# First attention layer of a two-layer kernel: the softmax-times-values work regrouped into three visits on odd beats, projections and the output product on even beats

## The chip, the cores and the metric

The kernel runs on one core of a Trainium2 chip. The metric is the device time of one execution in microseconds (us), lower is better. A core has TensorE (PE, matmuls), VectorE (DVE), ScalarE (ACT), GpSimd (POOL) and a DMA-issuing engine (SP). The engines run their own streams in order and meet through semaphores.

## The reference: what is computed

Two transformer layers over 8 batches of 512 tokens by 128 features, 16 heads of 8 features, all in float32. The change touches only the attention of the first layer, which is causal:

```
h = layernorm(x) * (1 + ca) + sa
q, k, v = h @ Wq + bq, h @ Wk + bk, h @ Wv + bv
scores = q k^T / sqrt(8), masked above the diagonal
ctx = softmax(scores) v
x = x + ga * (ctx @ Wo + bo)
```

After it come a mixture of experts (layer 0), a second attention with a linear bias, and a spiking feed-forward (layer 1).

## The kernel before

**Tiling.** A batch is 512 tokens, a group is 4 heads of one batch, so there are 4 groups in a batch and 32 in the layer. Scores are held transposed (keys on the partitions, queries along the columns), with q and k each in three bf16 parts side by side in `QP` and `KP`. Key tiles kt = 0 to 3 have 128 keys each; the causal mask leaves 512, 384, 256 and 128 query columns of them.

**Beats.** The order of all engines is written by hand in `attention_phase` as a loop over beats. A group has 6 beats (`BPG`), a batch 24. In this text beat 0 to 5 means the place in a group; "beat 14 of a batch" counts from the batch's start. Each engine runs the same loop and takes from each beat its own share. TensorE does in each beat, in this order (lines 800 to 829):

- M: `max_score`, a first pass over the scores of a group that comes 11 beats later, for the row maxima. A mask product and the score products go to a buffer `Mb` of two slots, and VectorE reduces each (L947, L951). A slot is refilled only when the reduction two before it is done. Beats 1, 2 and 5 of a group carry the longest reductions (128x1024), beat 0 the shortest.
- out: `out_proj` of the batch before, 4 float32 products into `Mb`, in one beat of a batch.
- S: `key_score`, the scores of the current group, into a ring `Sb` of three slots of 512 columns. Beats 0 to 3 fill two slots each (written S(0) to S(3), with a first and a second slot), beats 4 and 5 one each. ScalarE takes the exponential of each (L872). TensorE fills a slot when ScalarE has read what was put three slots earlier: `pe.wait_ge(s["s_read"], n - 2)` in `open_S`.
- the transposed maxima of a later group (L662), in beat 2, also through the ring `Sb`, read by ScalarE (L857) and sent by DMA into `QP`.
- V: `values`, exp(scores) times values in float32, 4 heads in 4 column strips at once (L766), added up in one bank `Ob`. Which pieces come in which beat stands in the table `CHUNKS`: beat 5 has kt 0, columns 0 to 256, then in the next group's beats 0, 1 and 2 the other half of kt 0, kt 1 (384 columns), and kt 3 with kt 2 (128 and 256 columns).
- fills: the layer norm's transposes (L392), and the projections q, k (L404) and v (L401) of later batches, each into one slot of `Sb`, at the beats of a batch that `LN_AT`, `Q_AT`, `K_AT` and `V_AT` name.

ScalarE follows in the same order, and copies `Ob` out (`read_O`, L900) once the last piece is there. The first piece of the next group (kt 0) waits for that copy (`oev`). GpSimd zeroes the triangle above the diagonal (L1057), makes the negated maxima (L490 to L493, `shifts`, beat 1), splits q and k in bf16 parts (L432 to L436, `split`), and prepares the output weights. `split` of q comes two beats after `Q_AT`. SP issues the DMAs.

```
        BPG = 6 if causal else 8
        LEAD = 11 if causal else LEAD1
...
                if n >= 3:
                    pe.wait_ge(s["s_read"], n - 2)
                return Sb[:, n % 3, :]
...
                    if kt == 0 and lo == 0:
                        if G > 0:
                            pe.wait_ge(s["oev"], G)
```

Of the kernel before, what the change touches and what calls it, by code (L numbers as in the profile page):

```python
# [512 lines left out]
def attention_phase(nc, dram, sb, layer):  # L513

    causal = layer == 0
# [3 lines left out]
    with ExitStack() as ctx:  # L519
# [13 lines left out]
        def bank(name, n=1):  # L533
# [11 lines left out]
        ALLG = NBATCH * GROUPS  # L545

        BPG = 6 if causal else 8
# [4 lines left out]
        SHIFT = 0.0 if causal else ALIBI_SHIFT  # L552

        LN_AT, Q_AT, K_AT, V_AT, RECIP_AT, CTX_AT, OUT_AT = (
            (14, 17, 20, 6, 9, 17, 19) if causal else (24, 26, 28, 8, 10, 20, 22))
        WEIGHTS_AT = 21 if causal else OUT_AT + 3

        CHUNKS = ({5: ((0, 0, 256),), 6: ((0, 256, 512),), 7: ((1, 128, 512),), 8: ((3, 384, 512), (2, 256, 512))}
                  if causal else
                  {6: ((0, 0, 256), (0, 256, 512)), 7: ((1, 0, 256),), 8: ((1, 256, 512),), 9: ((2, 0, 256),),  # L560
                   10: ((2, 256, 512),), 11: ((3, 0, 256),), 12: ((3, 256, 512),)})
        NCH = sum(len(c) for c in CHUNKS.values())
        OEV_AT = max(CHUNKS)
        END = BEATS + OEV_AT - BPG + 1

        NEXT_FILLS = {(6, 16): "eln", (6, 20): "elog", (7, 10): "erw"} if causal else {(6, 20): "sln"}

        EARLY = {0: "ln", 2: "q", 5: "k"} if causal else {0: "ln", 3: "q", 6: "k"}
        FIRST = 2

        UNITS = 3 if causal else 4
        UNIT_OF = {0: 0, 1: 1, 3: 1, 2: 2} if causal else {0: 0, 1: 1, 2: 2, 3: 3}
        CH_DONE = (2, 4, 5) if causal else (2, 4, 6, 8)

        def slots_S(beat):

            if not 0 <= beat < BEATS:
                return []
            G, t = divmod(beat, BPG)
            if causal and t >= 4:  # L580
                return [("exp", G, t, t - 4)]
            return [("exp", G, t, 0), ("exp", G, t, 1)]

        def fills(beat):

            out = []
            if (beat + 4) % BPG == 0 and 0 <= (beat + 4) // BPG < ALLG:
                out.append(("max", (beat + 4) // BPG))
            n, at = divmod(beat, BPB)
            if beat in EARLY:  # L590
                out.append((EARLY[beat], 1))
            for name, when, lead in (("ln", LN_AT, 2), ("q", Q_AT, 2), ("k", K_AT, 2), ("v", V_AT, 1)):
                if at == when and (FIRST if lead == 2 else 1) <= n + lead <= last_b:
                    out.append((name, n + lead))
            if (n, at) in NEXT_FILLS:
                out.append((NEXT_FILLS[(n, at)], 0))
            return out

        def chunks(beat):

            return [(beat - off) // BPG for off in CHUNKS if (beat - off) % BPG == 0 and 0 <= (beat - off) // BPG < ALLG], \
                   [off for off in CHUNKS if (beat - off) % BPG == 0 and 0 <= (beat - off) // BPG < ALLG]

# [31 lines left out]
        def _(pe):  # L635
# [104 lines left out]
            def values(G, off):  # L740

                b = G // GROUPS
                for kt, lo, hi in CHUNKS[off]:
                    pe.wait_ge(s["diag"], UNITS * G + UNIT_OF[kt] + 1)
# [84 lines left out]
        def _(a):  # L829
# [30 lines left out]
            def exp(G, t, c):  # L860
                src = filled(("exp", G, t, c))
                if not causal:
                    kt, a0 = t // 2, t % 2
                    if a0 == 0 and c == 0 and G > 0:
                        a.wait_ge(s["pv"], NCH * (G - 1) + CH_DONE[kt])
                    dst = E[:, kt, 2 * a0 + c, :]
                else:
                    if t % 2 == 0 and c == 0 and G > 1:
                        a.wait_ge(s["pv"], NCH * (G - 2) + CH_DONE[t // 2])
                    dst = (E0[:, G % 2, 2 * t + c, :] if t < 2 else  # L870
                           E13[:, G % 2, 2 * (t - 2) + c, :] if t < 4 else E2[:, G % 2, c, :])
                nc.scalar.activation(dst, src, ACT.Exp).then_inc(s["s_read"], 1)  # L872
# [21 lines left out]
            def read_O(G):  # L894
                b, g = divmod(G, GROUPS)
                a.wait_ge(s["pv"], NCH * (G + 1))
                if g == 0 and b > 0:
                    a.wait_ge(s["gath"], 16 * b)
                    a.wait_ge(s["compact"], 16 * b)
                nc.scalar.activation(Oev[:, g, :], Ob[:, 0, :], ACT.Copy).then_inc(s["oev"], 1)  # L900

            for beat in range(START, END):
                for _, G, t, c in slots_S(beat):
                    exp(G, t, c)
                tops = [name for name in fills(beat) if name[0] == "max"]
                if causal:
                    for name in tops:
                        shift_rows(name[1])
                G, off = divmod(beat - OEV_AT, BPG)
                if off == 0 and 0 <= G < ALLG:  # L910
                    read_O(G)
                if causal and beat % BPB == 12 and 1 <= beat // BPB <= 3:
                    w, src = ((sb["w_raw"]["w1"], "w1"), (sb["w_raw"]["w3"], "w3"), (sb["w2"], "w2"))[beat // BPB - 1]
                    a.dma_start(w[:], dram[src]).then_inc(sb["experts_loaded"], 16)
                if causal and divmod(beat, BPB) == (4, 12):
                    a.wait_ge(sb["experts_loaded"], 48)
                    nc.scalar.activation(sb["hi"]["w3"][:], sb["w_raw"]["w3"][:], ACT.Copy).then_inc(ex["hi3"], 1)
                if causal and divmod(beat, BPB) == (7, 1):
                    route_exp(nc, a, sb, ex, 0)
                for name in fills(beat):  # L920
                    if name[0] == "max":
                        if not causal:
                            shift_rows(name[1])
                    elif name[0] == "ln":
                        read_hT(name[1])
                    elif name[0] == "v":
                        read_v(name[1])
                    elif name[0][0] == "e":
                        start_experts(name[0])
                    elif name[0] == "sln":  # L930
                        start_spikes()
                    else:
                        read_qk(*name)
# [85 lines left out]
        def _(p):  # L1019
# [41 lines left out]
            for beat in range(START, END + 2):  # L1061
# [11 lines left out]
                if not causal and beat == 0:  # L1073
                    xb = sb["x"][:, last_b * SEQ:]
                    p.wait_ge(ex["t1"], NBATCH)
                    p.tensor_tensor(xb, xb, sb["ctxT"][:], ALU.add).then_inc(ex["xup"], 1)
                if EARLY.get(beat) in ("q", "k"):
                    split(EARLY[beat], 1)
                if at == LN_AT - 4 and 2 <= n + 2 <= last_b:
# [20 lines left out]
                if not causal and at == CTX_AT - 2 and 1 <= n <= last_b:  # L1100
                    finish_context(p, sb, s, n - 1)
                if at == WEIGHTS_AT % BPB and 0 <= n - WEIGHTS_AT // BPB <= last_b:
                    if n == WEIGHTS_AT // BPB:
                        p.wait_ge(sb["gates_ready" if causal else "gates_late"], 16)
                    finish_weights(p, sb, s, layer, n - WEIGHTS_AT // BPB)

# [988 lines left out]
```

## Time and profile before

| | us |
|---|---|
| median of 3 runs | 1028.89 |
| lowest and highest | 1027.29, 1029.31 |
| the profiled execution, its own time | 1028.94 |
| its span in the trace | 1027.2 |
| the first attention layer in the trace | from about 25 to 314 |

A row of the trace's timeline gives start, length, engine, line, operation and a count of merged instructions; in brackets stands how long the engine had been idle and what released it. A float32 matmul is two records, so that a piece of four heads shows as x8. Busy time of TensorE overlaps itself, since matmuls are pipelined; the distance between the starts of two rows is what one takes from the stream.

### The profile page before, as it was taken

Reading aid. Unit: us, or ns where it says so; the run is one execution under the profiler, and the core shown is the slowest. Engines: PE = TensorE matmul, PEld = TensorE weight load, DVE = VectorE, ACT = ScalarE, POOL = GpSimd, SP = SyncE. Lnnn points to the kernel's source line nnn. Section 1 sums busy time; section 2 is a strip of 40 time slices with the busy share of each in tenths; the row PEclk is TensorE's granted clock in tenths of the full one; section 3 lists DMA queues with packets and bytes.
Section 4 is the critical chain, followed back from the end, with each engine's and each line's share of the span. In section 5 each row is a group of like instructions: output and inputs, shape, how many; then the busy total and the mean of one; then the engine's idle time right before and its main releaser. Section 6 shows DMA issues by size and latency. Waiting matters only on the chain. (4 is left out here: it accounts for less than half of the span.)

```text
span 1027.2 us, 23002 instructions
## 1 busy us (share of the span) xinstructions
PE 931.0 (91%) x8664; PEld 513.0 (50%) x8664; DVE 776.5 (76%) x1319; ACT 747.8 (73%) x1380; POOL 541.3 (53%) x755
## 2 busy tenths in 40 slices
PE   4789989889888999999999799999999999989896
PEld 3234343343436888888888533333333333333575
DVE  4778878878864776767777678979788898994476
ACT  2388878878786566666665488888888888889663
POOL 4376766677632121322111078687777869666343
PEclk8599999999999999999999999999999999999999
DMA  7323332221104522425233021211202021100011
GB/s 181 96 74 121 114 104 78 74 76 50 51 26 124 167 82 74 114 90 148 61 106 96 20 84 30 59 35 53 75 14 77 13 84 35 56 13 14 25 32 52
DMA packets 63598, 73.91 MB, mean 72 GB/s; under 512 B 14136, under 2 KB 46008, under 8 KB 63104
## 3 DMA queue, kind: packets, MB, share of 16 engines
q1 hardware_dynamic: 62336, 69.23, 23.5%
q10 hardware_dynamic: 1152, 3.21, 1.0%
q8 instruction: 69, 1.13, 0.5%
q14 instruction: 41, 0.34, 0.1%
HBM read 39.24 MB, written 2.77 MB: 41 GB/s over the span
## 5 line engine op out<-in xcount | busy, mean ns | idle before, releaser
L872 ACT ACTIVATE at_E<-at_Sb 128x512 f32<-128x512 f32 x832 | 440.9, 597 | 75.7 <-PE at_Sb L718 70.2
L944 DVE TENSOR_REDUCE mx<-at_Mb 128x2 f32<-128x1024 f32 x242 | 280.6, 1216 | 40.3 <-PE at_Mb L681 39.1
L718 PE MATMUL at_Sb<-QP,KP 64*128 64x512 bf16 (+3 forms) x1024 | 202.3, 342 | 16.7 <-ACT full_k L419 7.1
L766 PE MATMUL at_Ob<-at_E,VP 128*32 128x256 f32 (+2 forms) x2816 | 204.5, 371 | 2.2 <-POOL at_E L1046 1.0
L1046 POOL TENSOR_TENSOR at_E<-at_E,factor 128x512 f32<-128x512 f32 x128 | 162.3, 1273 | 65.3 <-ACT at_E L872 55.7
L681 PE MATMUL at_Mb<-KP,QP 62*128 62x512 bf16 x996 | 169.7, 348 | 8.5 <-DVE mx L944 6.5
L947 DVE TENSOR_REDUCE mx<-at_Mb 128x2 f32<-128x768 f32 (+1 forms) x128 | 136.7, 1085 | 52.9 <-PE at_Mb L681 51.8
L1057 POOL TENSOR_SCALAR_AFFINE_SELECT at_E<-at_E 128x512 f32<-128x512 f32 x128 | 80.0, 645 | 71.8 <-ACT at_E L872 71.8
L718 PEld LDWEIGHTS at_Sb<-QP,KP 64*128 64x128 bf16 x1024 | 73.5, 95 | 82.6 <-ACT at_E L872 37.9
L766 PEld LDWEIGHTS at_Ob<-at_E,VP 128*32 128x32 f32 x2816 | 58.2, 108 | 88.1 <-issue 65.6
L1498 DVE TENSOR_TENSOR ex_hh<-ex_R,ex_th 128x512 f32<-128x512 f32 x88 | 64.6, 734 | 49.4 <-ACT ex_th L1435 48.7
L1435 ACT ACTIVATE ex_th<-ex_z 128x512 f32<-128x512 f32 x88 | 55.6, 631 | 63.5 <-DVE ex_z L1488 62.2
L1488 DVE SCALAR_TENSOR_TENSOR ex_z<-ex_Ab,columns,ex_up 128x512 f32<-128x512 f32 (+1 forms) x104 | 77.6, 747 | 29.2 <-ACT ex_up L1420 26.2
L1603 PEld LDWEIGHTS ex_Yb<-ex_w,ex_hh 128*128 128x128 f32 x704 | 91.1, 191 | 14.3 <-DVE ex_hh L1498 7.9
L681 PEld LDWEIGHTS at_Mb<-KP,QP 62*128 62x128 bf16 x996 | 51.2, 95 | 92.9 <-DVE mx L944 43.5
L1603 PE MATMUL ex_Yb<-ex_w,ex_hh 128*128 128x128 f32 x704 | 93.7, 276 | 3.7 <-DVE ex_hh L1498 3.6
L1420 ACT ACTIVATE ex_up<-ex_Bb,columns 128x512 f32<-128x512 f32 x96 | 65.2, 679 | 22.8 <-PE ex_Bb L1587 21.2
L1178 POOL TENSOR_TENSOR ex_rstd<-ex_ve,mhalf 128x4 f32<-128x4 f32 x8 | 8.2, 1020 | 128.0 <-DVE ex_ve L1172 128.0
L951 DVE TENSOR_REDUCE mx<-at_Mb 128x4 f32<-128x1024 f32 x64 | 58.9, 950 | 1.8 <-PE at_Mb L681 1.6
L766 PE MATMUL at_Ob<-at_E,VD 128*32 128x128 f32 (+1 forms) x1024 | 59.9, 329 | 0.0
L1585 PE MATMUL ex_Ab<-ex_h_hi,ex_w_hi 128*128 128x512 f32 x104 | 50.3, 483 | 3.0 <-PEq L519 1.3
L900 ACT ACTIVATE Oev<-at_Ob 128x512 f32<-128x512 f32 x64 | 38.2, 597 | 7.3 <-PE at_Ob L766 7.3
(213 smaller groups left out, 1441.8 us busy)
## 6 DMA issues: line engine op xcount, KB each, us to landing
QP<-q SPq DMA_DIRECT2D x96, 128.0 KB, 2.4
KP<-k SPq DMA_DIRECT2D x91, 128.0 KB, 2.4
ex_R<-rw_dram SPq DMA_DIRECT2D x32, 256.0 KB, 3.5
ctxN<-Oev SPq DMA_DIRECT2D x16, 256.0 KB, 2.5
denB<-rdram SPq DMA_DIRECT2D x64, 64.0 KB
ex_R<-rw_dram SPq DMA_DIRECT2D x16, 224.0 KB, 3.5
ex_R<-rw_dram SPq DMA_DIRECT2D x16, 192.0 KB, 3.3
ex_R<-rw_dram SPq DMA_DIRECT2D x16, 160.0 KB, 2.8
```

What stands on the lines that cost most here:

```text
L681: return pe.matmul(out[:, c, at:at + width], QP[p0:p0 + ROWS_M, b % 2, hp, qt * P:(qt + 1) * P], KP[p0:p0 + ROWS_M, b % 2, hp, 0:width], s ...
L718: return pe.matmul(out[:, at:at + SEQ - q0], KP[p0:p0 + ROWS_H, b % 2, 2 * g + a, kt * P:(kt + 1) * P], QP[p0:p0 + ROWS_H, b % 2, 2 * g + ...
L766: last = pe.matmul(Ob[VW * i:VW * (i + 1), 0, q0:q1], weights_of(b, G, kt, i, q0), moving, start=(kt == 0 and q0 == 0), stop=False, skip_g ...
L872: nc.scalar.activation(dst, src, ACT.Exp).then_inc(s["s_read"], 1)
L944: v.tensor_reduce(mx[:, G % 2, :, t % 2, t // 2], src, AX.X, ALU.max).then_inc(s["m_read"], 1)
L947: v.tensor_reduce(mx[:, G % 2, :, t % 2, qt], src[:, :, 0:(qt + 1) * P], AX.X, ALU.max)\
L1046: p.tensor_tensor(blocks, blocks, factor[:, GROUP * g:GROUP * (g + 1), :], ALU.mult)\
L1057: last = p.affine_select(out=blocks, in_=blocks, compare_op=ALU.is_ge, fill=0.0, base=0, pattern=[[0, GROUP], [1, P]], channel_multiplier=-1)
L1420: nc.scalar.activation(up3[:, q, :], Bb[:, q, :], ACT.Identity, bias=b3[:, j:j + 1]).then_inc(s["u3"], 1)
L1488: v.scalar_tensor_tensor(z[0:rows, q, :], Ab[0:rows, q, :], b1[0:rows, j:j + 1], up3[0:rows, q, :], ALU.add, ALU.mult).then_inc(s["z"], 1)
L1498: v.tensor_tensor(hh[:, r % 2, :], R[:, r % RING, :], th[:, r % 2, :], ALU.mult)\
L1603: last = pe.matmul(Yb[:, 0, t * P:(t + 1) * P], hidden[:, t * P:(t + 1) * P], w2[:, j, :], start=(j == 0 and t == 0), stop=(j == N - 1), s ...
```

## The change

It alters the causal branch only. The pieces of the values product are now kt 0 whole (512 columns) in beat 5, kt 1 (384) in beat 1 and kt 3 with kt 2 (128 and 256) in beat 3 of the next group. Layer norm stays on beat 14 of a batch and v on beat 6, q moves from 17 to 16, k from 20 to 22, the output product from 19 to 20, the output weights on GpSimd from 21 to 22 and the early k of batch 1 from beat 5 to 4. So all fills stand on even beats, the values on odd ones. `read_O` moves from beat 2 (after the exponentials) to the head of beat 4 (before them). The marks of freed exp tiles follow (`CH_DONE`).

```diff
         LN_AT, Q_AT, K_AT, V_AT, RECIP_AT, CTX_AT, OUT_AT = (
-            (14, 17, 20, 6, 9, 17, 19) if causal else (24, 26, 28, 8, 10, 20, 22))
-        WEIGHTS_AT = 21 if causal else OUT_AT + 3
+            (14, 16, 22, 6, 9, 17, 20) if causal else (24, 26, 28, 8, 10, 20, 22))
+        WEIGHTS_AT = 22 if causal else OUT_AT + 3
 
-        CHUNKS = ({5: ((0, 0, 256),), 6: ((0, 256, 512),), 7: ((1, 128, 512),), 8: ((3, 384, 512), (2, 256, 512))}
+        CHUNKS = ({5: ((0, 0, 512),), 7: ((1, 128, 512),), 9: ((3, 384, 512), (2, 256, 512))}
                   if causal else
...
-        OEV_AT = max(CHUNKS)
+        OEV_AT = max(CHUNKS) + (1 if causal else 0)
...
-        EARLY = {0: "ln", 2: "q", 5: "k"} if causal else {0: "ln", 3: "q", 6: "k"}
+        EARLY = {0: "ln", 2: "q", 4: "k"} if causal else {0: "ln", 3: "q", 6: "k"}
...
-        CH_DONE = (2, 4, 5) if causal else (2, 4, 6, 8)
+        CH_DONE = (1, 3, 4) if causal else (2, 4, 6, 8)
...
             for beat in range(START, END):
+                done, off = divmod(beat - OEV_AT, BPG)
+                if causal and off == 0 and 0 <= done < ALLG:
+                    read_O(done)
                 for _, G, t, c in slots_S(beat):
                     exp(G, t, c)
...
-                G, off = divmod(beat - OEV_AT, BPG)
-                if off == 0 and 0 <= G < ALLG:
-                    read_O(G)
+                done, off = divmod(beat - OEV_AT, BPG)
+                if not causal and off == 0 and 0 <= done < ALLG:
+                    read_O(done)
```

**TensorE, beats 2 and 3 of a group without a fill** (L718 is S with two heads' pieces per slot, L662 the maxima, L766 the values, L692 and L681 the pass M). Before:

```order
L718 MATMUL at_Sb<-QP,KP 128x384
L718 MATMUL at_Sb<-QP,KP 128x128
L718 MATMUL at_Sb<-QP,KP 128x384
L718 MATMUL at_Sb<-QP,KP 128x128
L662 MATMUL at_Sb<-idb,nmx 32x128
L766 MATMUL at_Ob<-at_E,VP 32x128 x4
L766 MATMUL at_Ob<-at_E,VP 32x256 x4
L692 MATMUL at_Mb<-maskk,maskq 128x128 x2
L681 MATMUL at_Mb<-KP,QP 128x384 x2
L718 MATMUL at_Sb<-QP,KP 128x384
L718 MATMUL at_Sb<-QP,KP 128x128
L718 MATMUL at_Sb<-QP,KP 128x384
```

and now:

```order
L718 MATMUL at_Sb<-QP,KP 128x384
L718 MATMUL at_Sb<-QP,KP 128x128
L718 MATMUL at_Sb<-QP,KP 128x384
L718 MATMUL at_Sb<-QP,KP 128x128
L662 MATMUL at_Sb<-idb,nmx 32x128
L692 MATMUL at_Mb<-maskk,maskq 128x128 x2
L681 MATMUL at_Mb<-KP,QP 128x384 x2
L718 MATMUL at_Sb<-QP,KP 128x384
L718 MATMUL at_Sb<-QP,KP 128x128
L718 MATMUL at_Sb<-QP,KP 128x384
L718 MATMUL at_Sb<-QP,KP 128x128
L766 MATMUL at_Ob<-at_E,VP 32x128 x4
```

The two pieces of values that stood between S(2) and S(3) now stand behind S(3).

**TensorE, from beat 5 to beat 1.** Before:

```order
L718 MATMUL at_Sb<-QP,KP 128x256 x2
L766 MATMUL at_Ob<-at_E,VP 32x256 x4
L701 MATMUL at_Mb<-maskk,maskq 128x256 x2
L681 MATMUL at_Mb<-KP,QP 128x128 x4
L718 MATMUL at_Sb<-QP,KP 128x512 x2
L766 MATMUL at_Ob<-at_E,VP 32x256 x4
L692 MATMUL at_Mb<-maskk,maskq 128x128 x2
L681 MATMUL at_Mb<-KP,QP 128x512 x2
L718 MATMUL at_Sb<-QP,KP 128x512 x2
L766 MATMUL at_Ob<-at_E,VP 32x384 x4
```

and now:

```order
L718 MATMUL at_Sb<-QP,KP 128x256 x2
L766 MATMUL at_Ob<-at_E,VP 32x512 x4
L701 MATMUL at_Mb<-maskk,maskq 128x256 x2
L681 MATMUL at_Mb<-KP,QP 128x128 x4
L718 MATMUL at_Sb<-QP,KP 128x512 x2
L692 MATMUL at_Mb<-maskk,maskq 128x128 x2
L681 MATMUL at_Mb<-KP,QP 128x512 x2
L718 MATMUL at_Sb<-QP,KP 128x512 x2
L766 MATMUL at_Ob<-at_E,VP 32x384 x4
```

The second half of kt 0 no longer stands between S(0) and S(1); it is part of the piece ahead of S(0).

**ScalarE, beat 2 to 4, ahead of the batch's v** (L900 copies `Ob` out, L857 reads the maxima). Before:

```order
L872 ACTIVATE at_E<-at_Sb 128x512 x10
L857 ACTIVATE nrow<-at_Sb 32x128
L900 ACTIVATE Oev<-at_Ob 128x512
L872 ACTIVATE at_E<-at_Sb 128x512 x6
L424 ACTIVATE VP<-at_Sb 128x512
```

and now:

```order
L872 ACTIVATE at_E<-at_Sb 128x512 x7
L857 ACTIVATE nrow<-at_Sb 32x128
L872 ACTIVATE at_E<-at_Sb 128x512 x2
L900 ACTIVATE Oev<-at_Ob 128x512
L872 ACTIVATE at_E<-at_Sb 128x512 x4
L424 ACTIVATE VP<-at_Sb 128x512
```

The copy now comes two exponentials later. On GpSimd the split of q (beat 19 of a batch before, 18 now) passes from behind `shifts` of beat 19 to ahead of it.

## Rows read from the trace of the kernel before

**Rows 1.** The page: busy time of each engine over the span.

```profile
PE 931.0 (91%) x8664; PEld 513.0 (50%) x8664; DVE 776.5 (76%) x1319; ACT 747.8 (73%) x1380; POOL 541.3 (53%) x755
```

**Rows 2.** Busy time by stretch, four groups of one batch (length, busy by engine, granted clock, DMA).

```profile
91.66:100.73 9.07, 8.05 (x94) 3.33 (x93) 7.36 (x8) 6.78 (x14) 5.93 (x13) 1.00 0.39 130
100.73:109.68 8.95, 8.36 (x96) 3.83 (x96) 6.54 (x8) 7.72 (x16) 6.54 (x11) 1.00 0.00 1
109.68:116.27 6.59, 6.19 (x90) 2.66 (x87) 5.91 (x7) 6.08 (x14) 5.43 (x10) 1.00 0.44 123
116.27:124.84 8.57, 7.61 (x98) 3.52 (x95) 7.15 (x18) 6.96 (x14) 4.60 (x11) 1.00 0.47 143
```

**Rows 3.** Timeline of PE, the group without a fill (start us, length us).

```profile
109.68 0.28 PE L701 MATMUL at_Mb<-maskk,maskq 64*128 64x256 bf16 x2
...
109.92 0.38 PE L718 MATMUL at_Sb<-QP,KP 64*128 64x512 bf16 x2
110.23 0.64 PE L766 MATMUL at_Ob<-at_E,VP 128*32 128x256 f32 x8
110.80 0.23 PE L692 MATMUL at_Mb<-maskk,maskq 64*128 64x128 bf16 x2
...
111.08 0.38 PE L718 MATMUL at_Sb<-QP,KP 64*128 64x512 bf16 x2
111.39 0.85 PE L766 MATMUL at_Ob<-at_E,VP 128*32 128x384 f32 x8
112.18 0.23 PE L692 MATMUL at_Mb<-maskk,maskq 64*128 64x128 bf16 x2
...
112.46 0.38 PE L718 MATMUL at_Sb<-QP,KP 64*128 64x384 bf16 x4
112.78 0.23 PE L662 MATMUL at_Sb<-idb,nmx 128*32 128x128 bf16 x1
112.79 0.87 PE L766 MATMUL at_Ob<-at_E,VP 128*32 128x128 f32 x16
113.59 0.23 PE L692 MATMUL at_Mb<-maskk,maskq 64*128 64x128 bf16 x2
...
113.82 0.53 PE L718 MATMUL at_Sb<-QP,KP 64*128 64x384 bf16 x3
...
115.04 0.28 PE L701 MATMUL at_Mb<-maskk,maskq 64*128 64x256 bf16 x2 [0.40 <-DVE mx L947]
```

**Rows 4.** Timeline of ACT, end of k and the same group.

```profile
107.57 0.68 ACT L419 ACTIVATE full_k<-at_Sb,columns 128x512 f32<-128x512 f32 x1
...
112.88 1.09 ACT L872 ACTIVATE at_E<-at_Sb 128x512 f32<-128x512 f32 x2 [0.30 <-PE at_Sb L718]
...
114.48 2.02 ACT L872 ACTIVATE at_E<-at_Sb 128x512 f32<-128x512 f32 x4
```

**Rows 5.** Timeline of PE, a slot of the ring waited for.

```profile
108.31 0.28 PE L718 MATMUL at_Sb<-QP,KP 64*128 64x256 bf16 x1 [0.59 <-ACT full_k L419]
```

**Rows 6.** Timeline of PE: layer norm, q and the output product, each with what follows.

```profile
96.40 0.65 PE L392 MATMUL at_Sb<-ident,xn 128*128 128x128 f32 x4
96.99 0.23 PE L692 MATMUL at_Mb<-maskk,maskq 64*128 64x128 bf16 x2
...
99.67 1.12 PE L404 MATMUL at_Sb<-hT,columns 128*128 128x512 f32 x2
100.73 0.28 PE L701 MATMUL at_Mb<-maskk,maskq 64*128 64x256 bf16 x2
...
102.22 1.16 PE L343 MATMUL at_Mb<-wog,ctxT 128*128 128x128 f32 x8
103.31 0.39 PE L718 MATMUL at_Sb<-QP,KP 64*128 64x512 bf16 x2
```

**Rows 7.** Timeline of POOL: first and last of the three steps of q's split.

```profile
102.58 1.16 POOL L432 TENSOR_TENSOR full_q<-full_q,q 128x512 f32<-128x512 f32 x1
...
104.53 1.16 POOL L436 TENSOR_TENSOR q<-full_q,q 128x512 bf16<-128x512 f32 x1
```

## The prediction

> **What bounds the kernel now.** I read the page first: over the whole span TensorE is busy for 91%, VectorE for 76%, ScalarE for 73% [rows 1], so none is full and the answer lies in who waits for whom. Then the stage: only the first attention layer changes, so I cut one batch of it into its four groups with the view by windows [rows 2]. From the top these are the group with layer norm and q (9.07 us), the one with the output product and k (8.95), the one without a fill (6.59) and the one with v (8.57), together 33.18 us. The clock is at its upper level, 2.4 GHz (1.00), in all four. Busy in them are TensorE 30.21 us, ScalarE 27.53, VectorE 26.96 (sums of the rows). The reader is to see that three engines run at 81 to 91% of the time, coupled by a ring of three slots (scores) and one of two (maxima). In such a stage the order decides, not the amount of work. Last I read the timelines of the group without a fill [rows 3, 4].
>
> **Step sizes on TensorE**, as distances between starts [rows 3]: M to S takes 0.24, 0.28, 0.28 and 0.23 in beats 0 to 3 (128 bf16 columns tell 0.05, so I estimate 0.35 for beat 5, with 256 more than beat 0); S, both slots, to a values visit 0.31; a visit takes 0.57 with 256 columns, 0.79 with 384 and 0.80 with 128 and 256. So 128 more columns cost 0.22, and a visit of 512 will take 0.79 + 0.22 = 1.01. S followed by bf16 work takes about 0.22: the 0.31 holds some 0.09 for the turn to float32. I estimate q or k at 1.06, the output product at 1.09 and layer norm at 0.59 from their successors [rows 6], v at 1.09 like the output product, as it has the same four products.
>
> **The turnaround of a slot** carries the argument. S(2) starts at 112.46 and its exponential at 112.88 [rows 3, 4], 0.42 later. An exponential of a series starts 0.48 after the one before ((2.02 - 0.58) / 3, 0.58 being the last one's own length, an estimate) and a lone one lasts about 0.60. TensorE starts 0.06 after the read ends: full_k ends at 107.57 + 0.68 = 108.25, the waiting S starts at 108.31 [rows 4, 5]. So a slot is free 0.42 + 0.60 + 0.06 = 1.08 us after its S started, the second slot of a pair 1.56 after. In the kernel before, S(1) comes 1.16 after S(0) (111.08 - 109.92), so nothing waits. S(3) comes 1.36 after S(2) (113.82 - 112.46), and only its second slot is late, by 0.20. What keeps these distances long is the values visit between the two.
>
> The Trainium skill (Perfetto Trace Analysis, Optimization Strategy) says that the same gap repeating on the engine that should be saturated can mean too few buffers in PSUM for the next tile. The wait in [rows 5] is such a gap of the three-slot ring; by that rule the change, which asks more of the ring, makes a gap of each group.
>
> **The change part by part, group without a fill.** (1) One visit less: 256 columns leave a visit of 0.57 plus 0.09 for the turn, and come back as 0.44 in the 512: -0.22. (2) No visit in beat 0: S(1)'s second slot needs the first of S(0). Due is 0.24 + 0.24 + 0.28 = 0.76 after the group's start, free is 0.24 + 1.08 = 1.32: +0.56. (3) No visit between S(2) and S(3): due is 0.22 + 0.05 (maxima) + 0.23 = 0.50 after S(2), free is 1.56: +1.06, less the 0.20 waited now. The wait lies on TensorE's stream ahead of the visit of beat 3, and everything behind it moves. (4) The wait of M for VectorE in beat 5 (0.40 at 115.04, some 0.1 more in that stretch) goes, since M is asked for later: -0.45. Sum -0.22 + 0.56 + 0.86 - 0.45 = +0.75 by these terms. Followed instruction by instruction, with M of beat 0 held a little by VectorE's last reduction, I get 7.48 against 6.59, **+0.89**, and take this. The lower bound is +0.3, if ScalarE's reads free the slots 0.3 sooner at both places; the upper is +1.4, with nothing recovered at VectorE.
>
> What the waits do to ScalarE: it runs dry behind the 512 columns. From the fill of the last slot (beat 5) to that of S(0) pass 0.31 + 1.01 + 0.24, 1.56 us, with one exponential of 0.60 to do. It is not full, so this costs only what TensorE loses.
>
> **v on beat 6 of a batch.** v now stands alone between S(0) and S(1) and covers (2). (3) stays at 1.06. Steps without waits: 6.1 now (6.59 less 0.5 waited) - 0.22 + 1.09 + 0.09 = 7.06; with 1.06 and about 0.3 for VectorE, which has the statistics in these beats, 8.4 against 8.57: **-0.19**. **Layer norm and q.** Layer norm stands behind S(2) and covers (3) for the most part: its own slot waits 0.77 for the first of S(2). With 0.59 for (2): 5.88 + 0.59 + 1.06 + 0.09 + 0.77 + 0.59 = 8.98 against 9.07, about **-0.12**. **Output product and k.** The product goes ahead of S(2) and k behind the single slot of beat 4, so neither covers anything: 5.88 + 1.09 + 1.06 + 0.18 + 0.56 + 1.06 = 9.83 against 8.95; followed in order 9.79, **+0.84**. Moving the output weights and the product by one beat costs nothing: the context is ready about 1 us into that group. The split of q lasts 3.1 us [rows 7] and now precedes the negated maxima of beat 19, which makes the maxima's transpose of beat 20 about 0.6 us late; the ring wait behind it lasts longer and covers that. Were that cover gone, it would cost these 0.6 in six batches, 3.6 us.
>
> **The copy out of `Ob`** now comes at the head of beat 4, and the 512 columns wait for it. The visit of beat 3 ends, the copy takes 0.6, and TensorE meanwhile does M, S, M, S (0.23 + 0.22 + 0.35 + 0.31 = 1.1). It is ready about 0.3 us early: 0. The DMAs behind it (two of Oev, then k's stack) start two beats later, and k is needed only at beat 13.
>
> **Sum.** No fill: 7 batches (the first has other fills, taken at 0) x 0.89 = +6.2. v: 7 x -0.19 = -1.3. Layer norm and q: 6 x -0.12 = -0.7. Output product and k: 5 x 0.84 = +4.2, and +0.7 for batch 0, which has only k. In batch 6 a fill on beat 16 covers nothing, +0.9, and one on beat 20 covers (3), 0. Batch 7 has three groups with few fills and no passes for maxima at the end, between 0 and 0.89 each, I take 0.5: +1.5. Together **+11.5 us**. The rest of the program is the same. The profiled execution took 1028.94, its span is 1027.2, and the median of the runs is 1028.89, so the sum holds for both: 1028.9 + 11.5 = 1040.4.
>
> **The rivals.** *A, the ring does not bind.* ScalarE and VectorE have 5.7 and 6.2 us to spare in a batch [rows 2], and if they absorb (2) and (3), only the saved visits are left: 32 x 0.22 = 7 us, 1021.9. For it speaks that the largest loads of TensorE's beats are spread (v, q, k and the product no longer share a beat with values), against it that S(3)'s second slot starts in today's trace where the turnaround puts it. The Trainium skill (Perfetto Trace Analysis, Optimizing Tensor Performance) holds larger matmuls to be more efficient where possible; by that the time falls, as in A. *B, even.* The relief of the loaded groups is larger than I have it, about 1.4 us in a batch (VectorE's 6.2 us idle hold that much), and eats up the loss: 1028.9. *C, the copy binds.* If ScalarE comes to the copy over 0.3 us later than I have it, because exponentials take 0.55 apart instead of 0.48, the 512 columns wait in each group. At 0.3 us in 31 groups it adds 9 us: 1050. *D, the pieces stay in their places:* excluded, the instruction order shows them moved.
>
> **How the numbers follow.** Forecast 0.74, A 0.10, B 0.07, C 0.09. The likeliest gives 1040.4. Its own range, with the bounds +0.3 and +1.4 on the term that counts most (12 or 13 times), is 1033 to 1047. The range 1030 to 1049 adds part of B and C and leaves A out. About 0.2% (2 us) can be told from no change: faster 0.11, same 0.08, slower 0.81.
>
> **What would show it.** TensorE's waits for ScalarE at L718 grow from almost none to over a microsecond in each group, just ahead of S(1)'s second slot and S(3). The group without a fill takes 7.3 to 7.6, the one with the product and k about 9.8, the batch about 34.6. VectorE's share of busy time falls, and so does TensorE's wait for it at L701. ScalarE idles about 1 us ahead of the first exponential of a group. It is wrong if the batch takes 33.2 or less, or if the 512 columns (L766) wait for the copy at L900 or its successor.

## The result and the profile after

| | before | after |
|---|---|---|
| median, us | 1028.09 (4 runs, 1026.57 to 1029.31) | 1039.28 (4 runs, 1038.15 to 1041.05) |
| the profiled execution, its own time | 1028.94 | 1041.05 |
| its span | 1027.2 | 1039.3 |

The changed kernel takes 1.0111 times as long, with a 95% interval of 1.009 to 1.0132. Forecast was 1040.4. The time is right; how it is made up is in good part another, as the sections below show.

The page of the changed kernel, busy time by engine (answers to [rows 1]):

```profile
PE 939.0 (90%) x8408; PEld 511.0 (49%) x8408; DVE 777.6 (75%) x1319; ACT 750.4 (72%) x1380; POOL 544.7 (52%) x755
```

256 matmul records fewer, and more busy time. The work did not grow, the waits did, and part of a wait is counted as busy, as the rows below show. The view by windows, the same four groups of the batch (layer norm and q; output product and k; no fill; v; answers to [rows 2]):

```profile
95.79:104.72 8.93, 8.33 (x87) 3.24 (x85) 6.72 (x7) 7.56 (x15) 4.71 (x11) 1.00 0.39 128
104.72:114.53 9.81, 8.80 (x91) 3.80 (x88) 7.29 (x9) 7.18 (x15) 7.70 (x13) 1.00 0.01 3
114.53:121.76 7.23, 6.73 (x82) 2.53 (x79) 5.48 (x7) 6.06 (x13) 6.08 (x11) 1.00 0.39 110
121.76:130.14 8.38, 8.04 (x89) 3.58 (x86) 7.47 (x18) 6.96 (x13) 4.49 (x10) 1.00 0.54 164
```

They were 9.07, 8.95, 6.59 and 8.57. Two groups are a little shorter, the one with the product (+0.86) and the one without a fill (+0.64) longer; the batch goes from 33.18 to 34.35. The timeline of PE over the group without a fill (answers to [rows 3]):

```profile
114.53 0.28 PE L701 MATMUL at_Mb<-maskk,maskq 64*128 64x256 bf16 x2
...
114.77 0.38 PE L718 MATMUL at_Sb<-QP,KP 64*128 64x512 bf16 x2
...
115.26 0.38 PE L718 MATMUL at_Sb<-QP,KP 64*128 64x512 bf16 x1
115.83 0.39 PE L718 MATMUL at_Sb<-QP,KP 64*128 64x512 bf16 x1 [0.20 <-ACT at_E L872]
116.15 0.85 PE L766 MATMUL at_Ob<-at_E,VP 128*32 128x384 f32 x8
...
117.22 0.38 PE L718 MATMUL at_Sb<-QP,KP 64*128 64x384 bf16 x4
...
118.29 0.88 PE L718 MATMUL at_Sb<-QP,KP 64*128 64x384 bf16 x4 [0.20 <-ACT at_E L872]
119.09 0.86 PE L766 MATMUL at_Ob<-at_E,VP 128*32 128x128 f32 x16
119.88 0.23 PE L692 MATMUL at_Mb<-maskk,maskq 64*128 64x128 bf16 x2
...
120.12 0.27 PE L718 MATMUL at_Sb<-QP,KP 64*128 64x256 bf16 x1
120.12 0.27 PE L701 MATMUL at_Mb<-maskk,maskq 64*128 64x256 bf16 x1
...
120.76 1.06 PE L766 MATMUL at_Ob<-at_E,VP 128*32 128x512 f32 x8
121.76 0.28 PE L701 MATMUL at_Mb<-maskk,maskq 64*128 64x256 bf16 x2
```

S(0) starts at 114.77 and the second slot of S(1) at 115.83, 1.06 later. S(2) starts at 117.22; S(3) starts at 118.29, 1.07 later, its second slot (merged into the same row) at 118.78, 1.56 later, and the values behind it at 119.09. These are the turnarounds of a slot worked out ahead of the run (1.08 and 1.56), read off directly. The bracket says only 0.20, as the matmul before it is still counted as running. Distances between starts show the wait, the brackets understate it. VectorE is no longer waited for in beat 5 (no bracket at L701, where [rows 3] had 0.40). ScalarE over the same stretch:

```profile
115.18 2.07 ACT L872 ACTIVATE at_E<-at_Sb 128x512 f32<-128x512 f32 x4 [0.44 <-PE at_Sb L718]
117.64 1.08 ACT L872 ACTIVATE at_E<-at_Sb 128x512 f32<-128x512 f32 x2 [0.39 <-PE at_Sb L718]
...
120.02 0.60 ACT L900 ACTIVATE Oev<-at_Ob 128x512 f32<-128x512 f32 x1 [0.20 <-PE at_Ob L766]
120.53 1.08 ACT L872 ACTIVATE at_E<-at_Sb 128x512 f32<-128x512 f32 x2
122.41 1.09 ACT L872 ACTIVATE at_E<-at_Sb 128x512 f32<-128x512 f32 x2 [0.79 <-PE at_Sb L718]
```

It waits for scores at two places of the group (115.18 and 117.64) and for the values once (120.02); the row at 122.41 is the next group's first. TensorE waits for it at two places. Each waits for the other in turn: neither is full. The waits over the whole layer (engine, line, waited for: us in total, times, longest), of the kernel before:

```profile
ACT at_E L872 <- PE at_Sb L718: 38.2, 57, 5.4
PE at_Mb L701 <- DVE mx L947: 12.8, 21, 1.7
PEld at_Sb L718 <- ACT at_E L872: 5.9, 11, 0.9
```

and of the changed one (L950 is L947 moved down by three lines):

```profile
ACT at_E L872 <- PE at_Sb L718: 50.0, 69, 5.4
PEld at_Sb L718 <- ACT at_E L872: 29.0, 59, 1.0
PE at_Mb L701 <- DVE mx L950: 3.4, 7, 1.7
```

TensorE's weight load waits 59 times for a slot of the ring, 11 before. What the Trainium skill (Perfetto Trace Analysis, Optimization Strategy) says of the same gap repeating, that it can mean too few buffers, fits this trace, with 29.0 us of such waits at one place. No run gives the ring a fourth slot, so what another slot would do is not shown.

**The rest of the layer.** The start of M in beat 0 (L701 ahead of the four 62x128 products, where the stretches above begin too) serves as a mark of each group. Between the first mark, the last one and the end of the layer's last values lie:

| | before | after |
|---|---|---|
| first mark | 29.97 | 33.77 (+3.8) |
| 31 groups from it to the last mark | 267.46 | 271.05 (+3.6) |
| last mark to the end of the last values | 15.49 | 17.46 (+2.0) |
| from there to the end of the span | 714.3 | 717.0 (+2.7) |

The first line is not the change's: the load of `wmod`, which the first matmul waits for, is there at 10.17 us against 6.41, ahead of anything that was changed, and over the thirteen other profiles of this study the first mark lies at 28.9 to 31.0. The two lines between are the change's, 5.6 us together, of 10 to 11 by the medians. The last line takes 714.3 to 720.3 over all fourteen profiles. A part of it can be told. The experts' first six matmuls behind the layer, by windows, before and after:

```profile
314.22:315.68 1.46, 1.46 (x6) 1.21 (x7) 0.00 (x0) 0.00 (x0) 0.00 (x0) 1.00 0.16 29
323.56:326.25 2.69, 2.69 (x6) 2.12 (x7) 0.00 (x0) 0.00 (x0) 0.00 (x0) 0.50 0.34 111
```

The same work takes 1.23 us longer at a granted clock of 0.50 than at 1.00. In the changed kernel TensorE had stood for 1.55 and 1.27 us just before (at the last values and ahead of the experts), in the kernel before for 0.58 and 1.30. The experts' seventh product into `ex_Ab` stands 4.5 us behind the last values in the kernel before and in e9 and e10, 5.1 to 5.8 in the eleven others, all of which have the output weights on beat 22. The rest stays open: by median time less the two middle lines the profiles scatter from 745.2 to 750.8, with the kernel before (745.9) near one end and the changed one at the other.

### The profile page after: what moved, and what is told of

It is laid out like the page before. It is cut to its first block and busy times, and to the rows that moved or that the text cites. A ratio compares the mean times of both kernels' runs of the same rounds, so it can differ in the third digit from the quotient of the medians.

```text
span 1039.3 us, 22490 instructions
## 1 busy us (share of the span) xinstructions
PE 939.0 (90%) x8408; PEld 511.0 (49%) x8408; DVE 777.6 (75%) x1319; ACT 750.4 (72%) x1380; POOL 544.7 (52%) x755
## 5 line engine op out<-in xcount | busy, mean ns | idle before, releaser
L947 DVE TENSOR_REDUCE mx<-at_Mb 128x2 f32<-128x1024 f32 x242 | 280.8, 1218 | 39.8 <-PE at_Mb L681 38.6
L718 PE MATMUL at_Sb<-QP,KP 64*128 64x512 bf16 (+3 forms) x1024 | 211.5, 340 | 17.6 <-ACT at_E L872 7.8
L766 PE MATMUL at_Ob<-at_E,VP 128*32 128x256 f32 (+3 forms) x2560 | 197.2, 390 | 4.8 <-POOL at_E L1060 1.6
L681 PE MATMUL at_Mb<-KP,QP 62*128 62x512 bf16 x996 | 167.6, 347 | 11.9 <-DVE mx L947 9.9
L950 DVE TENSOR_REDUCE mx<-at_Mb 128x2 f32<-128x768 f32 (+1 forms) x128 | 137.4, 1086 | 44.4 <-PE at_Mb L681 44.3
L1060 POOL TENSOR_SCALAR_AFFINE_SELECT at_E<-at_E 128x512 f32<-128x512 f32 x128 | 82.4, 658 | 83.7 <-ACT at_E L872 83.7
L718 PEld LDWEIGHTS at_Sb<-QP,KP 64*128 64x128 bf16 x1024 | 74.6, 94 | 92.7 <-ACT at_E L872 59.6
L681 PEld LDWEIGHTS at_Mb<-KP,QP 62*128 62x128 bf16 x996 | 51.0, 95 | 97.8 <-DVE mx L947 48.9
L766 PEld LDWEIGHTS at_Ob<-at_E,VP 128*32 128x32 f32 x2560 | 53.0, 108 | 87.3 <-issue 63.4
L766 PE MATMUL at_Ob<-at_E,VD 128*32 128x128 f32 (+1 forms) x1024 | 59.9, 329 | 0.0
L900 ACT ACTIVATE Oev<-at_Ob 128x512 f32<-128x512 f32 x64 | 38.8, 606 | 9.1 <-PE at_Ob L766 9.1
```

Of the source, the lines that this page charges most:

```text
L681: return pe.matmul(out[:, c, at:at + width], QP[p0:p0 + ROWS_M, b % 2, hp, qt * P:(qt + 1) * P], KP[p0:p0 + ROWS_M, b % 2, hp, 0:width], s ...
L718: return pe.matmul(out[:, at:at + SEQ - q0], KP[p0:p0 + ROWS_H, b % 2, 2 * g + a, kt * P:(kt + 1) * P], QP[p0:p0 + ROWS_H, b % 2, 2 * g + ...
L766: last = pe.matmul(Ob[VW * i:VW * (i + 1), 0, q0:q1], weights_of(b, G, kt, i, q0), moving, start=(kt == 0 and q0 == 0), stop=False, skip_g ...
L947: v.tensor_reduce(mx[:, G % 2, :, t % 2, t // 2], src, AX.X, ALU.max).then_inc(s["m_read"], 1)
L950: v.tensor_reduce(mx[:, G % 2, :, t % 2, qt], src[:, :, 0:(qt + 1) * P], AX.X, ALU.max)\
L1060: last = p.affine_select(out=blocks, in_=blocks, compare_op=ALU.is_ge, fill=0.0, base=0, pattern=[[0, GROUP], [1, P]], channel_multiplier=-1)
```

## The experiments

Base is the kernel before or the changed one, as told. Times are medians. Ratios are against the kernel before as it ran beside each experiment, with medians of 1028.5 to 1029.5; where two experiments did not run side by side, the ratios compare them better than the medians.

| | base, edit | us | ratio (95%) | no fill | v | LN, q | product, k |
|---|---|---|---|---|---|---|---|
| | before | 1028.9 | 1 | 6.59 | 8.57 | 9.08 | 8.95 |
| | after | 1039.28 | 1.0111 | 7.23 | 8.38 | 8.93 | 9.81 |
| e1 | after, values first | 1047.51 | 1.0185 (1.0153 to 1.0217) | 7.54 | 8.78 | 9.58 | 10.12 |
| e6 | e1, copy earlier | 1049.03 | 1.0194 (1.0169 to 1.022) | 7.03 | 8.38 | 10.4 to 11.4 | 10.31 |
| e3 | after, last values on beat 2 | 1040.47 | 1.0098 (1.0073 to 1.0123) | 6.92 | 8.38 | 9.58 | 9.87 |
| e4 | before, fills moved | 1038.81 | 1.0082 (1.0057 to 1.0107) | 6.59 | 8.58 | 9.05 | 9.88 |
| e8 | e4, split left behind the maxima | 1031.49 | 1.0015 (1.0005 to 1.0024) | 6.59 | 8.57 | 9.08 | 8.96 |
| e9 | before, only the split moved | 1032.84 | 1.0028 (1.0018 to 1.0038) | 6.59 | 8.57 | 9.10 | 10.00 |
| e7 | after, split behind the maxima | 1037.97 | 1.0076 (1.0062 to 1.009) | 7.23 | 8.38 | 8.93 | 9.79 |
| e10 | e3, split behind the maxima | 1034.78 | 1.0057 (1.0041 to 1.0072) | 6.92 | 8.38 | 9.60 | 9.24 |
| e11 | e7, kt 0 in two halves again | 1032.91 | 1.0039 (1.0024 to 1.0054) | 6.90 | 8.57 | 8.61 | 9.52 |
| e5 | e8, fills on beats without values | 1025.39 | 0.9964 (0.9951 to 0.9978) | 6.59 | 7.48 | 9.07 | 8.72 |
| e12 | e5, layer norm one beat later, normalising two | 1026.51 | 0.9978 (0.9964 to 0.9992) | 6.59 | 7.98 | 8.92 | 8.72 |
| e13 | e5, normalising one beat earlier | 1022.58 | 0.9934 (0.991 to 0.9958) | 6.59 | 7.49 | 8.38 | 8.71 |

The last four columns are the steady groups of a batch in each profile. In most batches they repeat within a profile to 0.03 us, so they decide where the time alone can't; a few groups are longer (10.2 for 8.95 in the kernel before), and the first and the last batches differ.

**e1, the values of beats 1 and 3 ahead of the scores.**

```diff
+                first = causal and beat % BPG in (1, 3)
+                if first:
+                    for G, off in zip(*chunks(beat)):
+                        values(G, off)
...
-                for G, off in zip(*chunks(beat)):
-                    values(G, off)
+                if not first:
+                    for G, off in zip(*chunks(beat)):
+                        values(G, off)
```

> The changed kernel, but in beats 1 and 3 TensorE does the values ahead of the scores instead of behind them; nothing is added or removed. Ring theory (TensorE loses about 0.6 us ahead of S(1)'s second slot and 1.1 us ahead of S(3)'s, because no values stand between the scores): both waits go, the group without a fill falls from 7.23 to 6.3-6.8 us, since the copy out of Ob at the head of beat 4 now comes late for the 512 columns and gives back 0.3-0.7 us. The batch falls from 34.35 to 31.7-32.8, the time from 1039.3 to 1021-1029. Rival (what costs is the long 512-column visit, or the fills' new beats): no more than 3 us from the changed kernel, 1036-1042.

It missed, to the slow side, and the rival's 1036 to 1042 did too. I had put values between S(0) and S(1) and overlooked that this takes them from between S(1) and S(2). The timeline of PE shows the wait moved on by one score, and a new one ahead of the 512 columns:

```profile
118.81 0.39 PE L718 MATMUL at_Sb<-QP,KP 64*128 64x512 bf16 x2
...
119.31 0.38 PE L718 MATMUL at_Sb<-QP,KP 64*128 64x384 bf16 x2
119.89 0.39 PE L718 MATMUL at_Sb<-QP,KP 64*128 64x384 bf16 x2 [0.20 <-ACT at_E L877]
...
123.75 1.06 PE L766 MATMUL at_Ob<-at_E,VP 128*32 128x512 f32 x8 [0.64 <-issue]
...
132.52 1.06 PE L766 MATMUL at_Ob<-at_E,VP 128*32 128x512 f32 x8 [0.33 <-ACT Oev L905]
```

From 118.81 to 119.89 pass 1.08 us. S(0) to S(3) have three gaps between them. The kernel before has a visit of values in each, the changed one in one, e1 in two; on beats 1 and 3 values can fill at most two, in whatever order a beat is written. And the 512 columns now stand 0.64 and 0.33 us, in the group without a fill and in that with v, the second ascribed to the copy (L905 here), which has come nearer to them. So one gap more was filled and nothing won. The other two groups grew as well (9.58 and 10.12 against 8.93 and 9.81); what holds them was not taken apart.

**e6, e1 with the copy at the head of beat 3** (the edit of e1, and `OEV_AT = max(CHUNKS)`).

> As the kernel before, and the copy out of Ob at the head of beat 3, where its last piece is now done, instead of beat 4. Ring theory with the copy as next limit: another 2-6 us less, 1017-1024, and no wait of the 512 columns (L766) for the copy. If the copy does not bind, the two are within 1 us.

It missed too. The groups without a fill and with v gain 0.51 and 0.40 on e1, but the one with layer norm and q takes 10.4 to 11.4 against 9.58, and the time is no better. In it TensorE waits 1.17 us for the negated maxima (L662, from GpSimd); it was not taken apart further.

**e3, the last values on beat 2.**

```diff
-        CHUNKS = ({5: ((0, 0, 512),), 7: ((1, 128, 512),), 9: ((3, 384, 512), (2, 256, 512))}
+        CHUNKS = ({5: ((0, 0, 512),), 7: ((1, 128, 512),), 8: ((3, 384, 512), (2, 256, 512))}
```

> The changed kernel with kt 3 and kt 2 back in beat 2 (behind the scores), the copy at the head of beat 3; 512 columns and all fills stay where the change put them. Ring theory: the 1.1 us ahead of S(3) go, the 0.6 us ahead of S(1) stay, VectorE takes back 0.4: group without a fill 6.6-6.9 us, time 1022-1031. Rival (512 columns or fills are the cost): 1036-1042.

With values between S(2) and S(3) again the group without a fill takes 6.92, as the ring has it. The time doesn't follow and lies in the rival's range. The group with layer norm and q grows from 8.93 to 9.58: TensorE waits there 0.50 us for the maxima and 0.58 for a slot for q. And in the group with the product it stands at the transposed maxima. The timeline of PE:

```profile
106.36 0.40 PE L718 MATMUL at_Sb<-QP,KP 64*128 64x384 bf16 x4
107.56 0.22 PE L662 MATMUL at_Sb<-idb,nmx 128*32 128x128 bf16 x1 [0.80 <-POOL nmx L493]
```

That is another wait than the ring's, at the same place. The changed kernel has it too, of the same length:

```profile
108.59 0.40 PE L718 MATMUL at_Sb<-QP,KP 64*128 64x384 bf16 x4
109.80 0.22 PE L662 MATMUL at_Sb<-idb,nmx 128*32 128x128 bf16 x1 [0.81 <-POOL nmx L493]
...
110.18 0.38 PE L718 MATMUL at_Sb<-QP,KP 64*128 64x384 bf16 x4
```

S(3) starts there 1.59 us after S(2), both slots at once, so that the ring's 1.56 is just over when the maxima are through.

**e4, the kernel before with the fills' new beats only** (the diff of the change without `CHUNKS`, `OEV_AT`, `CH_DONE` and the copy).

> The kernel before with the fills' new beats alone (q 16, k 22, product 20, weights 22); values in four visits and the copy as before. Ring theory: the moved fills leave the beats that carry values, the group with q gains about 0.1, the one with the product and k 0.2-0.3, the time is 1024-1029. Rival (the fills' new beats are what costs): over 1033.

The rival had it: the moves of the fills alone cost most of what the whole change costs (ratios 1.0082 and 1.0111). The group with the product takes 9.88, and the first batch's 10.88. Timeline of PE in both:

```profile
73.46 0.22 PE L662 MATMUL at_Sb<-idb,nmx 128*32 128x128 bf16 x1 [2.02 <-POOL nmx L493]
...
75.92 2.07 PE L404 MATMUL at_Sb<-hT,columns 128*128 128x512 f32 x2
...
108.86 0.22 PE L662 MATMUL at_Sb<-idb,nmx 128*32 128x128 bf16 x1 [1.08 <-POOL nmx L493]
```

**e8, e4 with the split of q on beat 19, where it was.**

```diff
-                if at == Q_AT + (2 if causal else 1) and FIRST <= n + 2 <= last_b:
+                if at == Q_AT + (3 if causal else 1) and FIRST <= n + 2 <= last_b:
```

> The kernel before with the fills' new beats, as e4_fills_only, but GpSimd's split of q stays on beat 19 of a batch, behind the negated maxima as in the kernel before. Theory now: what the fills' moves cost is that split ahead of the maxima (TensorE waits 1.08 us for nmx in the group with the product and k, 2.0 us in batch 0). Then that group falls from 9.88 to 8.7-9.1 us and the time to 1026-1031. Rival (the product on beat 20 or k on beat 22 costs by itself): the group stays over 9.4, the time over 1034.

Group 8.96, time 1031.49, half a microsecond above the range, and 7.3 us less than e4 by the medians, 6.9 by the ratios. On TensorE the fills' moves are nearly free; on GpSimd one beat of the split is not.

**e9, the reverse: the kernel before with only the split one beat earlier** (`at == Q_AT + 1`).

> The kernel before with one move alone: the split of q on beat 18, ahead of the negated maxima, instead of 19. Nothing on TensorE, VectorE or ScalarE moves. Theory: the maxima's transpose waits 1.0-1.5 us for nmx in the group with the product and k, six batches, and the time rises to 1033-1038. Rival: within 2 us of the kernel before.

Group 10.00 against 8.95, time +3.4 us on the kernel before that ran beside it (1029.46), 2.9 by the ratio: the sign and the group as expected, the time just under the range. The timeline of POOL, with the maxima (L490 to L493) behind the three steps of the split:

```profile
101.98 1.16 POOL L432 TENSOR_TENSOR full_q<-full_q,q 128x512 f32<-128x512 f32 x1 [1.45 <-ACT full_q L419]
...
103.93 1.16 POOL L436 TENSOR_TENSOR q<-full_q,q 128x512 bf16<-128x512 f32 x1
...
105.51 0.22 POOL L493 TENSOR_TENSOR nmx<-nm,nmx 128x16 bf16<-128x16 f32 x1
```

and what waits for them on PE:

```profile
105.88 0.22 PE L662 MATMUL at_Sb<-idb,nmx 128*32 128x128 bf16 x1 [0.99 <-POOL nmx L493]
```

**e7, the changed kernel with the split behind the maxima** (the edit of e8).

> The changed kernel with the split of q back behind the negated maxima. Ring theory: the slot for S(3) comes free 1.56 us after S(2) whatever GpSimd does, S(3) is at 1.59 now, so the group with the product and k stays at 9.7-9.8 us, and only batch 0 gains a little: 1036-1040. Rival (the split is the whole cost, the ring nothing): the group falls to 8.9-9.1, the time to 1030-1034.

9.79 against 9.81: with three visits the ring holds S(3) at this place whatever GpSimd does. The maxima no longer wait, and the wait of S(3) is there instead, 1.08 us after S(2) at 104.84:

```profile
105.92 0.88 PE L718 MATMUL at_Sb<-QP,KP 64*128 64x384 bf16 x4 [0.20 <-ACT at_E L872]
```

The first batch's group goes from 9.51 to 8.61. So the visits, with the copy and the marks that go with them, cost 6.5 us with the split out of the way (e8 to e7). The split costs some 7 us with four visits (e8 to e4). With three the times tell it badly: 1.3 us by the medians, 3.6 by the ratios, whose intervals touch. The group with the product tells it well: 0.92 us with four visits (8.96 to 9.88), 0.02 with three. Two waits at one place don't add.

**e10 and e11, visits put back with the split out of the way.** e10 is e3 with the edit of e8, e11 is e7 with kt 0 in two visits again.

> The kernel with the last values on beat 2 (kt3 and kt2 together, copy out at the head of beat 3), now with GpSimd's split of q behind the transposed maxima. Ring theory with GpSimd's order as the second wait: both waits ahead of S(3) are gone, so the group with the output product and k goes from 9.87 to 8.9 to 9.1, the group without fills stays 6.92, layer norm and q stay 9.58 (hT comes late behind the copy): 1033 to 1036 us. Theory that the exponentials themselves (ScalarE) bound the group: it stays within 0.2 of 9.87, and the time at 1039 to 1042 us.

The group with the product falls from 9.87 to 9.24 and the time by 5.7 us (4.2 by the ratios); the 8.9 to 9.1 was a little low, since k now waits 0.47 for its slot of the ring. e11 puts one of the two missing separations back on top of e7:

```diff
-        CHUNKS = ({5: ((0, 0, 512),), 7: ((1, 128, 512),), 9: ((3, 384, 512), (2, 256, 512))}
+        CHUNKS = ({5: ((0, 0, 256),), 6: ((0, 256, 512),), 7: ((1, 128, 512),), 9: ((3, 384, 512), (2, 256, 512))}
-        CH_DONE = (1, 3, 4) if causal else (2, 4, 6, 8)
+        CH_DONE = (2, 4, 5) if causal else (2, 4, 6, 8)
```

> The changed kernel with the key block kt0 in two visits again (beats 5 and 0 of a group, half of it each), and GpSimd's split of q behind the transposed maxima. Ring theory (a score tile waits for a slot of the ring where another stands just ahead of it): values on beat 5 go between S(4)-M and S(0)'s neighbour, so that 0.56 us of waits ahead of S(1)'s second half goes, and one more visit costs 0.22: the group without fills 7.23 -> 6.85 to 6.95, the output product and k 9.8 -> 9.4 to 9.5; the time 1032 to 1036 us. Theory that the number of visits decides (fewer is faster): the group without fills 7.23 + 0.22 = 7.45, the time 1043 to 1048 us.

A visit more, and 5.1 us less than e7 (3.8 by the ratios, whose intervals lie apart); the group without a fill goes from 7.23 to 6.90. This decides against the number of visits and for the ring. The Trainium skill (Perfetto Trace Analysis, Optimizing Tensor Performance) holds larger matmuls to be more efficient when possible. In themselves they are: the 512 columns take 1.00 (120.76 to 121.76) where two visits of 256 take 0.57 each and a turn. The time goes the other way, as the visit was also what held two scores apart.

**e5, four visits, the fills on beats 3, 4 of a group, where no values are** (q 16, k 22, v 9, product 21, split on 19).

> The kernel before (values in four visits, beats 5, 0, 1, 2) with the fills on beats without values: q 16, k 22, v 9, output product 21, weights 22, the split of q on beat 19 behind the maxima. No TensorE beat holds values and a projection, and values stay between the S pairs. Expected by both theories to be the fastest: v's group 8.57 to 8.0-8.3, the product's 8.95 to 8.4-8.9, the time 1018-1028.

1025.39, faster than both kernels. The group with v takes 7.48 against 8.57, a larger gain than expected. The group with layer norm keeps a wait of 0.80 for the maxima, behind the normalising on GpSimd. Two runs go at that wait. e12 sets the layer norm's transposes to beat 15, one later (the expectation says earlier), and moves the normalising on GpSimd from beat 11 to 13, behind the maxima.

> The kernel with four visits and the fills on beats without values, with the layer norm one beat earlier and its normalising on GpSimd behind the shifts. GpSimd's order as the wait: the 0.8 us for the negated maxima in the group with layer norm and q goes, 9.07 -> 8.3 to 8.6, six times; 1025.4 -> 1019 to 1023 us. Rival: the transposed layer input comes later than q's projection wants it, so that the wait moves to q: the group stays 9.0 to 9.4, and the time 1024 to 1028 us.

The rival took it, with the group just under its range: the maxima are on time and q waits for the layer input. The timeline of PE:

```profile
96.08 1.10 PE L404 MATMUL at_Sb<-hT,columns 128*128 128x512 f32 x2 [0.80 <-ACT hT L410]
```

**e13** leaves the layer norm on 14 and puts GpSimd's two steps a beat earlier, into a stretch in which it waits.

```diff
-                if at == LN_AT - 4 and 2 <= n + 2 <= last_b:
+                if at == LN_AT - (5 if causal else 4) and 2 <= n + 2 <= last_b:
                     front_powers(p, sb, s, n + 2)
-                if at == LN_AT - 3 and 2 <= n + 2 <= last_b:
+                if at == LN_AT - (4 if causal else 3) and 2 <= n + 2 <= last_b:
                     normalise(n + 2)
```

> The kernel with four visits and the fills on beats without values, with GpSimd's powers and normalising of the layer norm one beat earlier, in a stretch in which it waits 2.32 us for an exponential (from 86.4 us of that kernel's trace). GpSimd's order as the wait: the negated maxima come 0.7 to 1.0 us sooner, the 0.8 us that TensorE waits for them in the group with layer norm and q goes, 9.07 -> 8.2 to 8.5, six times: 1025.4 -> 1020 to 1023 us. Rival, the ring or hT takes the place of the wait: the maxima are on time, but the group stays at 8.8 to 9.1 and the time at 1024 to 1027 us.

The group takes 8.38, the time 1022.58, ratio 0.9934. That is clear of the kernel before; against e5 the intervals overlap a little, and the group is what shows the gain. The timeline of PE at the place of the wait, which is gone:

```profile
92.29 0.38 PE L718 MATMUL at_Sb<-QP,KP 64*128 64x384 bf16 x4
92.72 0.22 PE L662 MATMUL at_Sb<-idb,nmx 128*32 128x128 bf16 x1
```

## Why the prediction came out, point by point

- **The turnaround** (slot free 1.08 us after its S, the second slot 1.56): held, measured 1.06 and 1.07 for the first, 1.56 for the second. e11 and e3 put values back at one gap each and the group without a fill falls by 0.33 and 0.31.
- **A visit of 512** at 1.01: 1.00.
- **The groups.** v -0.19: measured -0.19. Layer norm and q -0.12: -0.14. Product and k +0.84: +0.86. Without a fill +0.89: **+0.64**, the term that was mis-sized; the prediction's own terms had added up to +0.75, and it took the larger figure from following the order by hand. (For v its terms give -0.15 and for layer norm and q -0.09, so those two agree with less than the second decimal.) The chain from 119.88 shows where: S(4), M and S(5) run into one another, S and M in turn from 120.12, and S(4) to the 512 columns take 0.64 us (120.12 to 120.76). I had put S, M and S in a row there.
- **The multiplication by seven failed.** The gain of a steady group was taken for every batch. The 31 groups grew by 3.6 us, not by some 10: the seven groups without a fill by 3.2 in place of 6.2, the five with the product and k by 2.7 in place of 4.2. In two of the batches the group without a fill took 7.23 and 8.09 already before, and 7.22 and 7.92 after: TensorE waited there for VectorE (0.58 and 1.45 at L701), and the ring's waits take the place of that. A delay behind which another wait stands is not paid twice. Two longer groups of before (10.2 and 10.13) became 9.82 and 8.38, and that was not foreseen: the first held a wait of 1.07 for a DMA (QP, at 135.38), the second, behind the 1.45, ran at a granted clock of 0.54 and 0.55 for its first 3.8 us, where v took 1.95 instead of 1.16.
- **The output weights at nothing: failed.** The prediction moved them from beat 21 to 22 for free, and looked at the batches in which something follows. In the last batch they stand on GpSimd just ahead of the last triangle, and the layer's last values wait for that. Timeline of POOL in the changed kernel, and of PE before and after:

```profile
317.59 1.23 POOL L1060 TENSOR_SCALAR_AFFINE_SELECT at_E<-at_E 128x512 f32<-128x512 f32 x2 [2.63 <-ACT at_E L872]
318.78 0.46 POOL L331 TENSOR_TENSOR wog<-columns,gates 128x128 f32<-128x128 f32 x1
...
319.74 1.26 POOL L335 TENSOR_TENSOR x<-x,brow 128x512 f32<-128x512 f32 x1
320.95 0.64 POOL L1060 TENSOR_SCALAR_AFFINE_SELECT at_E<-at_E 128x512 f32<-128x512 f32 x1
```

```profile
311.41 1.50 PE L766 MATMUL at_Ob<-at_E,VP 128*32 128x384 f32 x24 [0.58 <-POOL at_E L1057]
```

```profile
321.64 0.64 PE L766 MATMUL at_Ob<-at_E,VP 128*32 128x256 f32 x8 [1.55 <-POOL at_E L1060]
```

  In the kernel before the same three steps end ahead of three triangles in a row, and the wait is 0.58. From the last mark to the end of the last values pass 15.49 and 15.48 us in the two kernels with the weights on beat 21 (before, e9), and 16.70 to 17.46 in the twelve with them on 22, e8 with four visits (17.37) among them. So some 1.9 us come with the fills' move and not with the visits. That the weights alone make them was read from the trace; no run moved them alone, and e13 with the weights back on 21 was not tried.
- **The split of q, 0.6 us late and covered by the ring:** the cover is real (e7: 0.02 us in the group). Its size was too low: the maxima are 0.81 late in the changed kernel, and uncovered the split costs 0.92 (e4) to 1.05 us (e9) in a group. In the first batch, whose group was forecast at +0.7 and grew by 1.23, it isn't covered: 0.90 of that goes in e7. "Were that cover gone, 3.6 us" became 7 (e8 to e4), as the first batch alone pays 3.15 there (10.88 against 7.73).
- **The copy out of `Ob` at nothing:** held in the steady groups, no wait at L766 for L900. In the last two groups, without passes for maxima, the 512 columns wait for it after all, 0.48 and 0.54 (310.77 and 318.16). The prediction had named such a wait as a sign of being wrong; it is there, in two groups of 32.
- **Batch 7 at +1.5** for three groups: the one ahead of the last mark is +0.44, the stretch behind it +2.0, for the reasons above.

So the forecast of the time was right in good part by luck. The mechanism, the ring, was right and binds where it was said to, but the groups and the end that the prediction added up to +11.5 show +5.6 in the profiles. Some 5 us of the medians' difference lie outside the stretch that the prediction looked at. The lower clock at the experts makes 1.2 of them in the profiled pair; the remainder stays open.

**The rivals.** A (the ring does not bind) falls with 59 waits for 11. B assumed relief of 1.4 us a batch; it was 0.33 in the two groups. C needed the copy late in every group, it was late in two. D was excluded.

## What to carry to other kernels

Work that seems to burden a beat can be what keeps two users of a small ring apart: before regrouping it, measure from start to start how long a slot takes to come back (1.08 us here) and check each pair of neighbours against that. When a table of beats moves a step, follow its helpers on the other engines too, in the last round as well as in the steady one: 2.2 us of GpSimd work ahead of a triangle of 0.6 us that TensorE wants went with some 1.9 us at the layer's end. And where two waits end at one place, removing one shows nothing there; remove each and then both. The group with the product takes 9.81 in the changed kernel, 9.87 without the one (e3), 9.79 without the other (e7), 9.24 without both (e10).

## What the runs showed that I had not expected

- Score products of 64 rows and the M pass of 64 rows run side by side where the kernel puts them on different halves of the rows: an L718 and an L701 row start at the same 120.12. Three steps took 0.64 us there.
- In e4, after TensorE had stood for 2.02 us at the maxima of the first batch, its clock fell. The view by windows of the stretch that begins a microsecond later:

```profile
74.50:77.90 3.40, 3.40 (x14) 1.17 (x10) 1.82 (x2) 2.08 (x4) 1.57 (x3) 0.50 0.01 2
```

  A granted clock of 0.50 is the lower level, 1.2 GHz; just before it is 0.98 and behind it 1.00. The projection of k took 2.07 us there (that of q 1.12 in [rows 6]). So the 10.88 of this group hold more than the wait of 2.02. Behind the wait of 1.08 us at the same instruction in a steady batch (108.86) the granted clock stays at 1.00.
